# Moving two LayerNorm steps between GpSimd, VectorE and ScalarE in a fused attention and FP4 feed-forward kernel

## The edit

The second norm's addition of epsilon and its normalization move from GpSimd to VectorE; the power of -1/2 stays on GpSimd. The first norm is done in pieces of two tiles: VectorE normalizes tiles 0 to 9, 12 and 13, ScalarE tiles 10, 11, 14 and 15 (as scale and bias, for which VectorE makes -mean/deviation). The transposes of the rows wait for each piece. In steps 16 and 18 (the rows and the hidden rows of tile 15) both products with scales are VectorE's. TensorE has 19 idle products in front instead of 13, 7 new ones before the second half of the second scores, and others at the end. The scales of the weights are made in pieces, and the order of all engines is new.

```diff
--- before.py
+++ after.py
@@ -23,7 +23,11 @@
+    LATE = (NT, NT + 2)
     STEPS += [(None, NT - 3), (NT - 1, None), (None, NT - 2), (None, NT - 1)]
+
+    NORM_ACT = (5, 7)
...
+        def scaled(n):
+
+            return (s_v_late, LATE.index(n) + 1) if n in LATE else (s_v, n + 1 - sum(m < n for m in LATE))
+
+        def scaled_back(n):
+
+            return (s_xhq_late, LATE.index(n) + 1) if n in LATE else (s_xhq, n + 1 - sum(m < n for m in LATE))
...
+        def normed(q):
+
+            if q in NORM_ACT:
+                return s_xn_act, 2 * sum(z <= q for z in NORM_ACT)
+            return s_xn, 2 * (q + 1 - sum(z < q for z in NORM_ACT))
...
-            def inverse_deviations(c):
-                pool.wait_ge(s_ln1, 9 * (c + 1))
-                nc.gpsimd.tensor_tensor(rstd1[:, 4 * c:4 * c + 4], mv1[:, 4 * c:4 * c + 4, 1],
-                                        minus_half[:, 0:4], ALU.pow).then_inc(s_rstd1, 1)
-
-            def normalize(c):
-                pool.wait_ge(s_rstd1, c + 1)
-                for i in range(4 * c, 4 * c + 4):
-                    nc.gpsimd.tensor_scalar(xn[:, i, :], x_sb[:, i, :], mv1[:, i, 0:1], rstd1[:, i:i + 1],
-                                            ALU.subtract, ALU.mult).then_inc(s_xn_pool, 1)
+            pool.wait_ge(s_half, 1)
+
+            def inverse_deviations(c, p):
+                q = 2 * c + p
+                pool.wait_ge(s_ln1, 5 * (q + 1))
+                nc.gpsimd.tensor_tensor(rstd1[:, 2 * q:2 * q + 2], mv1[:, 2 * q:2 * q + 2, 1],
+                                        minus_half[:, 0:2], ALU.pow).then_inc(s_rstd1, 1)
...
-            def variance_eps2(i):
-                pool.wait_ge(s_mv, i + 1)
-                nc.gpsimd.tensor_tensor(ve2[:, :], mv2[:, 1:2], eps_col[:, :], ALU.add).then_inc(s_ve, 1)
-
             def inverse_deviation(i):
                 pool.wait_ge(s_ve, i + 1)
+
+                wait(pool, s_nm, i)
                 nc.gpsimd.tensor_tensor(rs2[:, :], ve2[:, :], minus_half[:, 0:1], ALU.pow).then_inc(s_rs, 1)
-
-            def normalize2(i):
-                n = step_of_rows(i)
-                pool.wait_ge(s_rs, i + 1)
-
-                wait(pool, s_v, last_rows(n) + 1)
-                nc.gpsimd.tensor_scalar(qsrc[:, n % 2, 0:D], xbo[:, i, :], mv2[:, 0:1], rs2[:, :],
-                                        ALU.subtract, ALU.mult).then_inc(s_nm, 1)
...
-            inverse_deviations(0)
-            inverse_deviations(1)
-            inverse_deviations(2)
-            normalize(2)
-            inverse_deviations(3)
-            normalize(3)
+            inverse_deviations(0, 0)
+            inverse_deviations(0, 1)
+            inverse_deviations(1, 0)
+            inverse_deviations(1, 1)
+            inverse_deviations(2, 0)
+            inverse_deviations(2, 1)
+            inverse_deviations(3, 0)
+            inverse_deviations(3, 1)
             divide_gate_up(0)
+            divide_gate_up(1)
             residual_row(0)
-            divide_gate_up(1)
...
-            for j in range(6, 11):
+            inverse_deviation(3)
+
+            for j in range(6, 10):
                 fp4_rows(j - 4)
-                variance_eps2(j - 3)
-                inverse_deviation(j - 3)
-                normalize2(j - 3)
                 scaled_rows(j - 3)
-
+                inverse_deviation(j - 2)
+
+            fp4_rows(6)
...
             scaled_rows(15)
-            scaled_rows(16)
             fp4_rows(15)
-            fp4_rows(16)
             scaled_rows(17)
             fp4_rows(17)
-            scaled_rows(18)
-            fp4_rows(18)
...
+            def normalize(c, p):
+                q = 2 * c + p
+                act.wait_ge(s_nmr, sum(z <= q for z in NORM_ACT))
+                for i in range(2 * q, 2 * q + 2):
+                    nc.scalar.activation(xn[:, i, :], x_sb[:, i, :], ACT.Identity, bias=nmr[:, i:i + 1],
+                                         scale=rstd1[:, i:i + 1]).then_inc(s_xn_act, 1)
...
-            def statistics(c):
+            def statistics(c, p):
+                q = 2 * c + p
                 dve.wait_ge(s_xin[c], 16)
-                for i in range(4 * c, 4 * c + 4):
+                for i in range(2 * q, 2 * q + 2):
                     nc.vector.bn_stats(stats1[:, i, :], x_sb[:, i, :]).then_inc(s_ln1, 1)
-                for i in range(4 * c, 4 * c + 4):
-                    dve.wait_ge(s_ln1, 9 * c + i % 4 + 1)
+                for i in range(2 * q, 2 * q + 2):
+                    dve.wait_ge(s_ln1, 5 * q + i % 2 + 1)
                     nc.vector.bn_aggr(mv1[:, i, :], stats1[:, i, :]).then_inc(s_ln1, 1)
-                dve.wait_ge(s_ln1, 9 * c + 8)
-                nc.vector.tensor_scalar(mv1[:, 4 * c:4 * c + 4, 1], mv1[:, 4 * c:4 * c + 4, 1], EPS, None,
+                dve.wait_ge(s_ln1, 5 * q + 4)
+                nc.vector.tensor_scalar(mv1[:, 2 * q:2 * q + 2, 1], mv1[:, 2 * q:2 * q + 2, 1], EPS, None,
                                         ALU.add).then_inc(s_ln1, 1)
 
-            def normalize(c):
-                dve.wait_ge(s_rstd1, c + 1)
-                for i in range(4 * c, 4 * c + 4):
+            def shift(c, p):
+                q = 2 * c + p
+                dve.wait_ge(s_rstd1, q + 1)
+                nc.vector.scalar_tensor_tensor(out=nmr[:, 2 * q:2 * q + 2], in0=mv1[:, 2 * q:2 * q + 2, 0], scalar=-1.0,
+                                               in1=rstd1[:, 2 * q:2 * q + 2], op0=ALU.mult, op1=ALU.mult).then_inc(s_nmr, 1)
+
+            def normalize(c, p):
+                q = 2 * c + p
+                dve.wait_ge(s_rstd1, q + 1)
+                for i in range(2 * q, 2 * q + 2):
                     nc.vector.tensor_scalar(xn[:, i, :], x_sb[:, i, :], mv1[:, i, 0:1], rstd1[:, i:i + 1],
                                             ALU.subtract, ALU.mult).then_inc(s_xn, 1)
...
+            def variance_eps2(i):
+                dve.wait_ge(s_mv, i + 1)
+                nc.vector.tensor_scalar(ve2[:, :], mv2[:, 1:2], EPS, None, ALU.add).then_inc(s_ve, 1)
+
+            def normalize2(i):
+                n = step_of_rows(i)
+                dve.wait_ge(s_rs, i + 1)
+
+                wait(dve, s_v, last_rows(n) + 1)
+                nc.vector.tensor_scalar(qsrc[:, n % 2, 0:D], xbo[:, i, :], mv2[:, 0:1], rs2[:, :],
+                                        ALU.subtract, ALU.mult).then_inc(s_nm, 1)
...
+            def scaled_rows(n):
+                dve.wait_ge(s_inv, n + 1)
+                c = quant_cols(n)
+                nc.vector.tensor_tensor(blocks(qv[:, n % 2, c]), blocks(qsrc[:, n % 2, c]),
+                                        over(scales_of(n)[:, 2, :]), ALU.mult).then_inc(s_v_late, 1)
+
+            def fp4_rows(n):
+                dve.wait_ge(s_minus, n + 1)
+
+                dve.wait_ge(s_ft, n - 1)
+                c = quant_cols(n)
+                nc.vector.tensor_tensor(blocks(qdst[:, n % 2, c]), blocks(qv[:, n % 2, c]),
+                                        over(scales_of(n)[:, 1, :]), ALU.mult).then_inc(s_xhq_late, 1)
...
-            statistics(0)
-            statistics(1)
-            normalize(0)
-            statistics(2)
-            normalize(1)
-            statistics(3)
+            statistics(0, 0)
+            statistics(0, 1)
+            normalize(0, 0)
+            statistics(1, 0)
+            normalize(0, 1)
+            statistics(1, 1)
+            normalize(1, 0)
+            statistics(2, 0)
+            normalize(1, 1)
+            statistics(2, 1)
+            statistics(3, 0)
+            normalize(2, 0)
+            shift(2, 1)
+            statistics(3, 1)
+            normalize(3, 0)
             remainder("k", 0, 7)
+            shift(3, 1)
             remainder("q", 0, 0)
...
-            for j in range(6, 11):
-                round_off(j - 3)
+
+            for j in range(6, 10):
+                variance_eps2(j - 3)
+                round_off(j - 4)
+                if j >= 8:
+                    result(j - 8)
+                theta(j - 1, 1)
+                normalize2(j - 3)
+                below_maximum(j - 1)
+                row_maxima(j - 3)
+                tanh_sum(j, 0)
+                row_scales(j - 3)
+                theta(j, 0)
+                row_inverses(j - 3)
                 inverse_denominator(j - 2)
+                gate_tanh(j - 4)
                 residual(j - 2)
                 times_up(j - 4)
                 statistics2(j - 2)
-                tanh_sum(j, 0)
+                tanh_sum(j, 1)
                 aggregate2(j - 2)
-                theta(j, 0)
-                row_maxima(j - 2)
-                row_scales(j - 2)
-                tanh_sum(j, 1)
-                row_inverses(j - 2)
-                theta(j, 1)
-                result(j - 6)
-                below_maximum(j)
-                round_up(j - 2)
-                gate_tanh(j - 3)
...
+            result(11)
+            scaled_rows(16)
             gate_tanh(14)
...
             row_inverses(18)
```

(217 more changed lines are left out.)

550 lines of the change are left out of this document (254 added, 296 removed).

## The program it belongs to

```python
x = x + attn(layernorm(x))
x = x + ffn(layernorm(x))

# attn, one head, D = 128
q, k, v = x @ Wq.T + bq, x @ Wk.T + bk, x @ Wv.T + bv
qk = q @ k.T
theta = 0.5 + 0.2 * sigmoid(qk) + 0.15 * tanh(qk) + 0.1 * relu(qk)
out = softmax(theta) @ v @ Wo.T + bo

# ffn, 352 hidden; fq is the blockwise FP4 round trip, blocks of 16
gate, up = fq(x) @ fq(w_gate).T, fq(x) @ fq(w_up).T
y = fq(silu(gate) * up) @ fq(w_down).T
# fq: scale = max(max|block| / 6, 1e-12); round block / scale to 0, .5, 1, 1.5, 2, 3, 4, 6; times scale
```

## The kernel as it stood

| | before |
|---|---|
| median of 3 runs | 214.86 us (214.85 to 216.17) |
| the profiled execution, its own time / its span | 215.69 us / 213.9 us |
| TensorE busy | 197.2 us (92%) |
| VectorE busy | 183.4 us (86%) |
| ScalarE busy | 161.2 us (75%) |
| GpSimd busy | 88.2 us (41%) |
| TensorE / VectorE / ScalarE busy, 100 to 140 us | 39.65 / 37.16 / 35.42 us |
| granted TensorE clock, 0 to 10 / 10 to 20 / 20 to 200 us | 0.93 / 0.73 / 1.00 |
| starts of GpSimd's second norm (L325) of two tiles in the steady part | 105.66 and 116.19 us |
| TensorE's pieces of the chain between 153 and 168 us | 8 products with values 0.89, half of scores 1.29 to 1.30, 4 transposes 0.44, gate 0.69, up 0.59, down 0.67, 4 transposes of the step 0.44 us |
| chain that ended last, by engine | VectorE 42%, GpSimd 15%, issue 11%, TensorE 11%, ScalarE 2% |

### Profiler output for the unedited kernel

The page is one execution under the profiler, slowest core; times in us unless marked ns, Lnnn a source line. Parts: engine busy times, 40 slices in busy tenths (PEclk is TensorE's granted clock), DMA queues, the critical chain, the costliest instruction groups (busy, mean ns, idle before and its releaser), DMA issues.

```text
span 213.9 us, 3951 instructions
## 1 busy us (share of the span) xinstructions
PE 197.2 (92%) x1338; PEld 157.0 (73%) x1338; DVE 183.4 (86%) x390; ACT 161.2 (75%) x240; POOL 88.2 (41%) x130
## 2 busy tenths in 40 slices
PE   7597789999999999999999999999999998987894
PEld 7444558776977777878778878777778887985784
DVE  1946999989899898989898989898999999949770
ACT  2136899999979979898989899769799987533320
POOL 1497630782373414141414141614241333376431
PEclk9759999999999999999999999999999999999999
DMA  5600000000000000000000000000000000000000
GB/s 149 200 9 0 2 3 0 0 5 0 0 0 5 0 0 5 12 0 15 0 14 3 12 0 15 2 12 0 15 0 12 5 8 5 2 15 10 26 15 25
DMA packets 4921, 3.21 MB, mean 15 GB/s; under 512 B 870, under 2 KB 4390, under 8 KB 4902
## 3 DMA queue, kind: packets, MB, share of 16 engines
q1 hardware_dynamic: 4326, 2.71, 4.4%
q10 hardware_dynamic: 576, 0.26, 0.4%
HBM read 1.92 MB, written 1.05 MB: 14 GB/s over the span
## 4 chain that ended last, share of the span: by engine, by line
DVE 42%; POOL 15%; issue 11%; PE 11%; ACT 2%; DVEq 0%; POOLq 0%; ACTq 0%
DVE th L790 11%; POOL qsrc L325 6%; DVE ub L803 6%; DVE ub L810 6%; POOL rs L318 4%; DVE qv L874 3%; POOL qv L331 2%; DVE qsrc L846 2%; PE ps L1241 2%; PE ps L1270 2%; DVE qsc L855 2%; PE ps L1222 2%; DVE ga L837 2%; POOL ve L314 2%; DVE st L829 1%
## 5 line engine op out<-in xcount | busy, mean ns | idle before, releaser
L1241 PEld LDWEIGHTS ps<-vo,probT 128*128 128x128 f32 x512 | 63.8, 192 | 5.8 <-ACT probT L493 0.6
L1241 PE MATMUL ps<-vo,probT 128*128 128x129 f32 x512 | 67.4, 276 | 0.6 <-ACT probT L493 0.6
L493 ACT ACTIVATE probT<-ps 128x512 f32<-128x512 f32 x64 | 38.4, 610 | 7.4 <-PE ps L1229 6.8
L1229 PE MATMUL ps<-ident,ub 128*128 128x128 f32 x256 | 37.9, 275 | 1.8 <-DVE ga L837 0.9
L790 DVE SCALAR_TENSOR_TENSOR th<-th 128x1024 f32<-128x1024 f32 x32 | 38.9, 1216 | 0.0
L481 ACT ACTIVATE th<-ps 128x1024 f32<-128x1024 f32 x32 | 33.0, 1031 | 4.3 <-PE ps L1222 4.1
L1229 PEld LDWEIGHTS ps<-ident,ub 128*128 128x128 f32 x256 | 29.6, 141 | 8.1 <-DVE ga L837 3.1
L339 POOL TENSOR_TENSOR qdst<-qv,qsc 128x480 f32<-128x480 f32 (+2 forms) x19 | 17.5, 923 | 42.4 <-DVE qv L880 42.4
L487 ACT ACTIVATE ps<-ps 128x1024 f32<-128x1024 f32 x32 | 33.6, 1050 | 0.0
L484 ACT ACTIVATE th<-ps 128x1024 f32<-128x1024 f32 x32 | 33.1, 1034 | 0.0
L331 POOL TENSOR_TENSOR qv<-qsrc,qsc 128x480 f32<-128x480 f32 (+2 forms) x19 | 16.7, 879 | 36.0 <-DVE qsc L869 36.0
(11 more groups left out here) (94 smaller groups left out, 296.8 us busy)
## 6 DMA issues: line engine op xcount, KB each, us to landing
x_sb<-in_L_attn_x_dram SPq DMA_DIRECT2D x4, 256.0 KB, 5.5
out_dram<-xbo SPq DMA_DIRECT2D x16, 64.0 KB, 1.7
wgu_in<-in_L_ffn_w_gate_dram SPq DMA_DIRECT2D x1, 176.0 KB
wgu_in<-in_L_ffn_w_up_dram SPq DMA_DIRECT2D x1, 176.0 KB
wd_in<-in_L_ffn_w_down_dram SPq DMA_DIRECT2D x1, 176.0 KB, 6.3
w_in<-in_L_attn_Wk_dram ACTq DMA_DIRECT2D x1, 64.0 KB, 4.1
w_in<-in_L_attn_Wq_dram ACTq DMA_DIRECT2D x1, 64.0 KB, 4.8
w_in<-in_L_attn_Wo_dram ACTq DMA_DIRECT2D x1, 64.0 KB, 5.2
```

What stands on the lines that cost most here:

```text
L493: nc.scalar.activation(probT[:, i % 2, bank_cols(g)], ps[:, b, :], ACT.Exp, scale=0.1).then_inc(s_exp[g], 1)
L1229: ins = nc.tensor.transpose(ps[:, b, (t % 4) * P:(t % 4 + 1) * P], ub[:, i % 2, t * P:(t + 1) * P], ident[:, :])
L1241: ins = nc.tensor.matmul(ps_pv, probT[:, i % 2, t * P:(t + 1) * P], vo[:, t, 0:VC], start=t == 0, stop=t == NT - 1)
```

## Forecast, written ahead of the run

VectorE was taken as the chain's limit, with TensorE allowing 0.2 us a tile at most. 214.86 - 2.5 (start) - 1.0 (steady part) - 1.2 (end) = 210.2, said as 210.6 us for the new order; range 207.8 to 214.2.

## Timing with the edit

New time over old: 0.9625, so faster.

The changed kernel takes 207.07 us (206.93 to 207.19) against 214.86: the ratio is 0.9625, with a 95% interval of 0.9586 to 0.9663. That is 7.8 us less, where 4.3 were forecast and 207.8 was the lower end of the range. The profiled executions had spans of 205.0 us after and 213.9 before (own times 207.02 and 215.69), so the traces show 8.9 us, of which 0.8 is that the profiled execution before was above its median. In that execution TensorE's granted clock was 0.63, 0.50, 0.50 and 0.66 in the four stretches of 2 us from 8 to 16 us; it was 1.00 there in the changed kernel's. Of the 30 executions of the kernel before that were taken beside the experiments, 24 had a mean clock of 0.998 or more, against 0.992 in the profiled one.

A forecast was written before the change was run, and what follows sets the result against it.

The forecast's parts named there:

- the start: Wait for keys: tiles 8 to 15 of the first norm leave GpSimd for VectorE and ScalarE; scores 2.5 us earlier.
- the steady part: Per tile: VectorE's 0.56 us wait for GpSimd's norm goes against moved work; some 0.1 us a tile, 1.0 us over 13 tiles.
- the end: Last hidden tile's two steps on VectorE, 0.5 us; last rows' norm and step 16 also cheaper; together 1.2 us.
- 0.4 us given back for the new order: Whole kernel: the new static order may lose some of the gain, so 210.6 us instead of 210.2.
- The limit of TensorE: Steady part: TensorE's pieces on the chain add up to about 10.3 us a tile, allowing 0.2 us gain at most.
- The idle products that were to keep the clock: Start: six further idle products fill TensorE's wait before 8.24 us and may keep more of its clock, averaging 0.73.
- The way to a slower kernel: VectorE limits the chain, 7.2 us added uncovered, half the start's gain lost: about 217 us; slower by over 1% 0.08.

## Looking back

### Why the prediction had the direction right and the size wrong

The forecast was 210.6 us with a range from 207.8 to 214.2; the time was 207.07, below the range. The sum was 2.5 us for the start, 1.0 us for the steady part and 1.2 us for the end, with 0.4 us given back for the new order. In what follows the mark of a tile is the start of VectorE's maximum over the second half of its scores, read from the traces.

**The main cause of the outcome.** Two LayerNorm steps left GpSimd, and the new order of all engines put other work where their latency had been. With both steps given back to GpSimd in the new order the kernel took 213.57 us, so the two moves are worth 6.5 of the 7.8 us there; the rest of the change alone was worth 1.1 us against the kernel before, which took 214.69 us beside it. In the old order the same steps won next to nothing: the second norm on VectorE took 215.21 us against 215.07, and the first norm all on VectorE (none of it on ScalarE) 215.49 against 214.69, with 0.6 us won in the four of its ten executions in which the clock held. Both together in the old order were not run. As far as these runs go, moves and order are worth little apart and 7.8 us together.

**The steady part: the step that failed.** The prediction set VectorE's wait for GpSimd's norm, 0.56 us a tile, against some 0.45 us of work moved to it, and got 0.1 us a tile, 1.0 us in all (13 times 0.1 is 1.3; with the additions as it gave them, 0.46 to 0.52 us, the balance is 0.5 to 1.3 us). For the move in the old order that balance was right: between tiles 4 and 13 it gave 0.09 us a tile. But the changed kernel does not keep the old order. There the same nine tiles took 91.66 us in place of 94.66, or 10.18 us a tile in place of 10.52: 0.33 us a tile. Over the 13 tiles from the mark of tile 0 to that of tile 13 the gain was 5.2 us (125.79 against 130.96), where the sum had 1.0. Each half alone gave little between tiles 4 and 13 (93.87 us with the move alone, 94.87 with the new order and both norms on GpSimd). What the pair buys is that VectorE and GpSimd no longer hold TensorE up: it was busy in 91.41 of the 91.66 us, and before in 92.76 of 94.66 us, with nearly the same matmuls (660 and 658). With only the second norm given back to GpSimd in the new order (209.44 us), the chain that ended last had 41% of GpSimd from 80 to 104 us: the addition and the normalization put off the product behind them, for which TensorE waited. The chain was VectorE's and GpSimd's before, and in the changed kernel it is TensorE's, piece after piece, from 28 us to about 172 (but for one piece of ScalarE, 0.61 us); a part of it, start us, us, what (L1402 the step's transposes, L1344 half a tile's scores, L1363 products with values, L1374 gate, L1382 up, L1351 transposes):

```profile
113.84 0.44 PE ps L1402 x4
114.28 1.29 PE ps L1344 x6
115.58 0.89 PE ps L1363 x8
116.47 0.59 PE ps L1374 x2
117.06 0.89 PE ps L1363 x8
117.95 0.59 PE ps L1382 x2
118.55 0.44 PE ps L1351 x4
```

**The limit of TensorE was read a little too high.** The prediction added TensorE's pieces to 10.3 us a tile and allowed a gain of 0.2 us at most. It took 0.69 us for the gate, one piece of the chain before; in the full chain the gate mostly takes 0.59 us, and 4 x 0.89 + 2 x 1.29 + 5 x 0.44 + 0.59 + 0.59 + 0.67 = 10.19 us, the tile that was measured. (The fit to 0.01 us is partly luck: the nine tiles held eight products for down, not nine, and some 0.3 us of weight transposes.) So this bound gives the steady gain (10.52 - 10.19 = 0.33 us a tile), and the balance of VectorE in its old order does not. The prediction took the smaller of the two and had no reason from the rows to: which one holds depends on whether the new order hides the remaining latencies.

**Tiles 0 to 4 gave 2.2 us, which the sum did not reckon with.** This stretch took 34.13 us in place of 36.30. The difference is there without the moves: with both norms on GpSimd in the new order it took 33.62 us, while the second norm's move in the old order made it 37.00. About 1.3 us of it is work that TensorE now does outside this stretch (33.41 us busy against 34.72), the rest is less waiting.

**The start: the right place, about the right size, and one wrong reason.** Forecast 2.5 us. In the traces the second half of the first scores starts 3.65 us earlier and tile 0 comes 3.2 us earlier, of which up to 0.8 can be the fallen clock of the profiled execution before; some 2.4 us are left for the medians, an estimate. With the last eight tiles of the first norm back on GpSimd the kernel took at least 3.2 us more (210.27 to 210.53 us in two executions, 212.37 to 212.40 in two others). The idle products that were to keep the clock made no difference: with 13 in place of 19 the kernel took 207.03 us, and the clock stayed at 2.4 GHz. The mean of 0.73 between 10 and 20 us, from which the prediction argued, was that of one execution; 24 of 30 of that kernel's had a mean clock of 0.998 or more over the whole span, and their medians (214.99 and 214.62 us) are within 0.1 us of all executions' (215.07 and 214.69). So the clock is hardly any part of the gain in the median. It matters in another way: where TensorE waited for late rows between 14 and 18 us it fell to 1.2 GHz in one profiled execution and held in that of another kernel with the same waits, and that is about 2 us of spread. The moves thus also take away an exposure to the clock, which the prediction did not price.

**The end.** Forecast 1.2 us. Behind the mark of tile 15 the trace gains 1.9 us, but 1.3 of them had been given back from tile 13 to 15 (20.78 us against 19.45), as the changed kernel has more of the products with values behind it at that mark. From tile 13 to the end 0.5 us was won, so this term was put too high. The named reason, the products of the last tile on VectorE, does not show in the times: with these back on GpSimd the kernel took 207.01 us. The saving per product is real in the rows (0.52 against 0.79 us), and in the traces the way from tile 13 to the end is 0.4 us longer without it, but the times of four executions don't show it. Taking back the second norm's move changed this stretch by 0.4 us as well (52.48 against 52.11). How the 0.5 us divides stays open.

**The way to a slower kernel** was that VectorE gets 7.2 us that no wait covers. It got 7.9 us (5.6 and 2.3), and in the old order they just about ate the wait. In the new order they fit, though VectorE is busy 39.69 us of the 40 from 64 to 104 us, next to full; had TensorE's limit been lower, this would likely have been the next one.

### What to carry to other kernels

When a change moves work and rewrites the order too, don't price the move in the old order alone. Compute what each engine needs for one round from pieces without stalls; the least that any order allows is the largest of these sums, and the forecast lies between that and the old round, with a range that holds both. Before work goes back to or stays on GpSimd, look at what stands behind it in GpSimd's order and who waits for that: here an addition and a normalization put off a product, and TensorE waited for it.

### What the runs showed of the hardware

**GpSimd and VectorE held each other up.** A VectorE subtraction with a per-row scalar over 128x2048 float32 takes 1.28 us, and 1.94 to 2.14 us where GpSimd was at its normalization or its product of 128x480 when it began and 0.85 to 1.01 us of that product ran inside it. It goes the other way too: where the subtraction began first, at 124.80 us, GpSimd's addition on 128x1, begun at 124.94 us, lasted 1.20 us instead of the 0.19 that it took in the steady part before, and ended with it, while the subtraction kept its 1.29 us. Timeline of the changed kernel with the second norm on GpSimd:

```profile
124.80 1.29 DVE L849 TENSOR_SCALAR ub<-ub,rmax 128x2048 f32<-128x2048 f32 x1
124.94 1.20 POOL L331 TENSOR_TENSOR ve<-mv,eps_col 128x1 f32<-128x1 f32 x1 [0.29 <-DVE mv L872]
```

The Trainium skill's page "SBUF — State Buffer" (section "SBUF: two separate sides") calls the port pair that the two engines share an exclusive lock, for a VectorE instruction in one of its two-port modes or with two inputs in SBUF: whichever starts first keeps it for its whole instruction and the other blocks. The trace agrees in both directions as to who is held up; the subtraction grew by 0.66 us where it shared 0.85 to 0.87 us with the product, so not by all of the shared time. The kernel before (but for one, of 1.37 us) and the changed kernel have no such meeting at this instruction; where it came up, the 15 subtractions took VectorE 3.4 us more.

**TensorE's clock after stretches with little work is not the same in every execution.** With the last eight tiles of the first norm on GpSimd in the new order, TensorE was busy 0.58 and 0.94 us in the two times 2 us from 14 us on, and the granted clock fell to 0.50, that is 1.2 GHz; of four executions of this kernel two had a mean clock of 0.984 (212.37 and 212.40 us) and two of 1.00 (210.27 and 210.53 us). In the kernel with both norms on GpSimd, with 0.63 and 0.83 us busy in the same two stretches, the clock stayed at 1.00 in the profiled execution. The times of the changed kernel lie within 0.3 us.
